# A mixer step reordered: a large product between any two doubling levels, two POOL products a step earlier, a load halved

**Profiler page.** One profiled execution on the slowest core, in us unless ns is written; L12 is line 12 of the kernel. 1 busy time (PEld: TensorE's weight loads), 2 busy tenths in 40 slices (PEclk: granted clock), 3 DMA queues, 4 the chain that ended last, 5 costly groups with the idle time before them and its releaser, 6 DMA issues. The chain is left out here.

```text
span 3279.3 us, 88789 instructions
## 1 busy us (share of the span) xinstructions
PE 2515.6 (77%) x36484; PEld 1881.5 (57%) x36484; DVE 2281.7 (70%) x4343; ACT 1064.2 (32%) x2085; POOL 1322.7 (40%) x1009
## 2 busy tenths in 40 slices
PE   5564588888888888888887888861139999999998
PEld 2221255555555555555555555551139888898887
DVE  5444467777777777677777767657946878778785
ACT  4453143434334343434434343430011212212121
POOL 3555233333433333343434333311005565655655
PEclk8877699999899989989889998975569999999999
DMA  5777432323223232323223232213074453544443
GB/s 155 217 215 211 115 92 64 105 58 99 70 80 89 64 105 64 105 58 93 76 72 97 64 105 58 70 47 56 0 80 97 104 116 87 123 100 106 106 94 53
DMA packets 232546, 309.15 MB, mean 94 GB/s; under 512 B 50992, under 2 KB 170752, under 8 KB 230048
## 3 DMA queue, kind: packets, MB, share of 16 engines
q1 hardware_dynamic: 203552, 252.71, 28.6%
q0 software_dynamic: 28672, 51.46, 8.0%
HBM read 186.48 MB, written 107.15 MB: 90 GB/s over the span
## 5 line engine op out<-in xcount | busy, mean ns | idle before, releaser
L1237 POOL TENSOR_TENSOR x<-tt,hpm 128x512 f32<-128x512 f32 x320 | 382.7, 1217 | 597.7 <-DVE tt L1020 575.7
L1885 ACT ACTIVATE logits<-xb,b 128x512 f32<-128x512 f32 x256 | 168.0, 687 | 632.8 <-PE xb L1742 502.5
L1058 DVE TENSOR_TENSOR KG<-KG,full 128x512 f32<-128x512 f32 x192 | 168.8, 879 | 200.7 <-PE lv L755 102.1
L1759 PE MATMUL xb<-w_high,h_high 128*128 128x256 f32 x1024 | 292.2, 285 | 0.0
L1759 PE MATMUL xb<-w_high,h_low 128*128 128x256 f32 x1024 | 289.7, 283 | 0.0
L1759 PE MATMUL xb<-w_low,h_high 128*128 128x256 f32 x1024 | 289.7, 283 | 0.0
L1020 DVE SCALAR_TENSOR_TENSOR tt<-pj,col,bam 128x512 f32<-128x512 f32 x320 | 224.8, 743 | 82.3 <-PE pj L718 74.9
L131 POOL TENSOR_TENSOR w_low<-w,w_high 128x2048 fp32r<-128x2048 f32 x32 | 155.3, 4853 | 270.9 <-DVE w_high L127 259.4
L755 PEld LDWEIGHTS lv<-RF,KG 64*32 64x32 f32 x16384 | 163.3, 114 | 163.4 <-issue 162.9
L755 PE MATMUL lv<-RF,KG 64*32 64x32 f32 x16384 | 181.3, 212 | 90.2 <-DVE accm L1046 50.8
L1920 POOL DMA_INDIRECT out_dram<-out_rows,token x128 | 214.1, 1673 | 62.9 <-issue 37.2
(11 more groups left out here) (242 smaller groups left out, 5886.7 us busy)
## 6 DMA issues: line engine op xcount, KB each, us to landing
hs<-scratch_loT SPq DMA_DIRECT2D x64, 640.0 KB, 8.1
scratch_table<-tbl SPq DMA_DIRECT2D x32, 544.0 KB, 3.3
x<-in_x_dram SPq DMA_DIRECT2D x32, 512.0 KB, 5.1
scratch_hT<-hp SPq DMA_DIRECT2D x32, 512.0 KB, 5.8
hpm<-scratch_hT SPq DMA_DIRECT2D x32, 512.0 KB, 6.2
xm_in<-in_x_dram SPq DMA_DIRECT2D x32, 512.0 KB, 6.8
mb<-scratch_mod SPq DMA_DIRECT2D x32, 512.0 KB, 4.4
scratch_table<-mb SPq DMA_DIRECT2D x32, 512.0 KB, 5.3
```

The lines of the kernel that those rows point to most:

```text
L1058: nc.vector.tensor_tensor(K4[:, :, 0, :], K4[:, :, 0, :], f2[:, :, 1:2].to_broadcast([P, n, L]), ALU.mult)
L1237: nc.gpsimd.tensor_tensor(x5[:, slot, c, :], tt[:, (2 * s + c) % T_RING, :], hp[:, row.odd, c, 1:T + 1], ALU.add).then_inc(x5_done.sem, 1)
L1759: last = nc.tensor.matmul(xb.tile(f"Y{j}")[:, (k % 2) * C:(k % 2 + 1) * C], h[:, f, k * P:(k + 1) * P].bitcast(F32R), w[:, f, :].bitcast(F ...
L1885: xb.drain(nc.scalar.activation(h_raw[:, f // 2 % 2, f % 2, :], xb.tile(f"H{g}{f}")[:, 0:TB], ACT.Gelu, bias=b1[:, mid.odd, f:f + 1]), f"H ...
```

**Timings so far.**

| | before |
|---|---|
| median of 3 runs | 3292.12 us (3286.14 to 3299.06) |
| profiled execution, its own time | 3281.14 us |
| its span in the trace | 3279.3 us |
| busy over the span: PE, DVE, ACT, POOL | 2515.6, 2281.7, 1064.2, 1322.7 us |
| POOL additions x<-tt,hpm, 320 | 382.7 us busy |
| PE level scores lv<-RF,KG, 16384 | 181.3 us busy |

**Reference program.**

```python
h = _layernorm(x) * (1 + ca) + sa
b_a = x_last - h                                    # x_last: h one token earlier
lo = jnp.tanh((h + b_a * miu_x) @ A).reshape(5, B * T, 32)
miu = jnp.einsum('smk,skc->smc', lo, Bp).reshape(5, B, T, C) + lam
w_in, k_in, v_in, r_in, g_in = h[None] + b_a[None] * miu
w = td_miu + jnp.tanh(w_in @ tdA) @ tdB
k = k_in @ Wk.T * jnp.exp(jnp.minimum(w, 0.0))
v, r, g = v_in @ Wv.T, r_in @ Wr.T, jnp.tanh(g_in @ Wg1) @ Wg2
# per head, over the tokens:
#   y_t[i] = sum_j r_t[j] * (S[i,j] + u[j]*k_t[j]*v_t[i])
#   S[i,j] = S[i,j]*exp(w_t[j]) + k_t[j]*v_t[i]
yn = (y - y.mean(head)) / sqrt(y.var(head) + eps) * gamma + beta
x = x + ga * ((yn * g) @ Wo.T)
h = _layernorm(x) * (1 + cb) + sb                   # then RMS norm, router, 16 experts
```

**Modification.** The order of the work inside one step of the mixer is changed on all engines; the arithmetic is the same.

- PE: the new order of a step is miu W, miu K, transposes of `fin`, sums of squares, logits, level 2, tdA, miu V, tdB, level 4, K, level 8, RB, miu R, V, level 16, miu G, R, r32, WO, r64, G1, G2, KT, then level 1, KV and Y as before. Before, it was transposes, miu W, sums of squares, level 2, logits, miu K, level 4, tdA, miu V, level 8, tdB, K, level 16, RB, miu R, V, r32, WO, miu G, G2, R, r64, G1, KT.
- DVE and ACT: their work follows that order; on DVE the blend of G stands between level 16 and level 32, and the first doubling of `cur` stands behind `msr`, its merge behind the state S.
- POOL: `ba` is computed a step ahead, for `nxt` in place of `cur`, and `WoG` for `mid` in place of `old`; the addition on h2 is four instructions of 256 columns in place of one of 1024.
- The LoRA rows hs are loaded once, to 64 partitions; ACT copies them to the other 64. Loads of hT and x wait for level 2 and level 8.

```diff
@@ pool, step
                 if cur:
                     need(pool, acc_copied, cur, back=2)
                     settle(pool, keep)
                     nc.gpsimd.memset(acc[:, cur.odd, :, :], 0.0).then_inc(acc_zero.sem, 1)
-                    need_dma(pool, h_in, cur)
-
-                    pj.wait_drained(pool, cur, "miu41", back=1)
-                    for c in range(CT):
-                        last = nc.gpsimd.tensor_tensor(ba[:, c, :], hp[:, cur.odd, c, 0:T], hp[:, cur.odd, c, 1:T + 1],
-                                                       ALU.subtract)
-                    last.then_inc(ba_done.sem, 1)
-                if old:
-
-                    need_dma(pool, x_in, old)
-                    tl.wait_filled(pool, old, "WO1", back=1)
-                    nc.gpsimd.tensor_tensor(WoG[:, :, :], Wo[:, :, :], mb[:, old.odd, GA:GA + 1, :].to_broadcast([P, CT, C]),
-                                            ALU.mult).then_inc(wog_done.sem, 1)
...
+                if cur:
+                    add(cur, S_G)
                 if old:
                     need(pool, var_done, old)
                     nc.gpsimd.tensor_tensor(rstd[:, :], var[:, :], half[:, :], ALU.pow).then_inc(rstd_done.sem, 1)
-                if cur:
-                    add(cur, S_G)
+                if nxt:
+                    need_dma(pool, h_in, nxt)
+
+                    pj.wait_drained(pool, nxt, "miu41", back=1)
+                    for c in range(CT):
+                        last = nc.gpsimd.tensor_tensor(ba[:, c, :], hp[:, nxt.odd, c, 0:T], hp[:, nxt.odd, c, 1:T + 1],
+                                                       ALU.subtract)
+                    last.then_inc(ba_done.sem, 1)
                 if old:
                     need(pool, h2a_done, old)
-                    nc.gpsimd.tensor_tensor(h2[:, :, :], h2[:, :, :], mb[:, old.odd, SB:SB + 1, :].to_broadcast([P, NC, C]),
-                                            ALU.add).then_inc(h2_done.sem, 1)
+                    for q in range(NC):
+                        last = nc.gpsimd.tensor_tensor(h2[:, q, :], h2[:, q, :], mb[:, old.odd, SB, :], ALU.add)
+                    last.then_inc(h2_done.sem, 1)
+                if mid:
+                    need_dma(pool, x_in, mid)
+                    tl.wait_filled(pool, mid, "WO1", back=1)
+                    nc.gpsimd.tensor_tensor(WoG[:, :, :], Wo[:, :, :], mb[:, mid.odd, GA:GA + 1, :].to_broadcast([P, CT, C]),
+                                            ALU.mult).then_inc(wog_done.sem, 1)
+                if old:
                     need(pool, msr_done, old)
                     nc.gpsimd.tensor_tensor(rr[:, :], msr[:, :], half[:, :], ALU.pow).then_inc(rr_done.sem, 1)
@@ vector, end of the step
-                if cur:
-
-                    pj.wait_filled(dve, cur, "lv1_1")
-                    double(cur, 1)
-                    need(dve, acc_zero, cur)
-                    merge(cur, "lv1_", 1)
-
                 if old:
                     need(dve, ms_done, old)
                     nc.vector.tensor_scalar(msr[:, :], ms[:, :], 1.0 / C, RMS_EPS, ALU.mult, ALU.add)\
                       .then_inc(msr_done.sem, 1)
-                if mid:
-
+                if cur:
+                    pj.wait_filled(dve, cur, "lv1_1")
+                    double(cur, 1)
+                if mid:
                     lv.wait_filled(dve, mid, "KV")
...
+                if cur:
+                    need(dve, acc_zero, cur)
+                    merge(cur, "lv1_", 1)
@@ sync
                 src = dram["loT"].rearrange("h k (s b r) -> b (h k) s r", s=NS, b=NB)[row.n]
-                for k in range(2):
-                    sp.dma_start(hs[2 * LR * k:2 * LR * (k + 1), :, :], src).then_inc(H_in.sem, 16)
+                sp.dma_start(hs[0:2 * LR, :, :], src).then_inc(H_in.sem, 16)
@@ scalar, behind the squares of old
+                if nxt:
+                    need(act, H_in, nxt)
+                    nc.scalar.activation(hs[2 * LR:P, :, :].bitcast(F32R), hs[0:2 * LR, :, :], ACT.Copy)\
+                      .then_inc(twice_done.sem, 1)
```

More of the change, by code:

```diff
@@ L606, in mixer @@
                    [0, 1, 2, 0, 1, 2, 0, 1, 2, 0, 1, 2, 0, 1, 2, 1, 2, 0, 1, 2, 0, 1, 2])
-        lv = Banks(ctx, nc, 3, 3, [f"{job}{o}" for job in ("lv2_", "lv4_", "lv8_", "lv16_", "r32_", "G2", "r64_",
-                                                           "KT") for o in range(2)] + ["KV", "Y0", "Y1"], "lv",
-                   [0, 1, 2, 0, 1, 2, 0, 1, 2, 0, 1, 2, 0, 1, 2, 1, 0, 1, 2])
+        lv = Banks(ctx, nc, 3, 3, [f"{job}{o}" for job in ("lv2_", "lv4_", "lv8_", "lv16_", "r32_", "r64_", "G2",
+                                                           "KT") for o in range(2)] + ["KV", "Y0", "Y1"], "lv")
         tl = Banks(ctx, nc, 6, 2, ["XT0", "XT1", "SS", "LG", "RB0", "RB1", "WO0", "WO1"], "tl")
@@ L618, in mixer @@
         h_in = [sig(f"mx_h_in{k}") for k in range(2)]
-        H_in = sig("mx_H_in", 2, 16)
+        H_in, twice_done = sig("mx_H_in", 1, 16), sig("twice_done")
         x_in = [sig(f"mx_x_in{k}", 2) for k in range(2)]
@@ L662, in load_h @@
                 src = dram["loT"].rearrange("h k (s b r) -> b (h k) s r", s=NS, b=NB)[row.n]
-                for k in range(2):
-                    sp.dma_start(hs[2 * LR * k:2 * LR * (k + 1), :, :], src).then_inc(H_in.sem, 16)
+                sp.dma_start(hs[0:2 * LR, :, :], src).then_inc(H_in.sem, 16)
             def step(nxt, cur, mid, old, fin):
                 if nxt:
+                    if mid:
+                        lv.wait_filled(sp, mid, "lv2_1")
                     need(sp, x5_done, nxt, back=2)
+                    settle(sp, keep)
                     sp.dma_start(hp[:, nxt.odd, :, 1:T + 1], dram["hT"][nxt.n].rearrange("(c p) t -> p c t", p=P))\
@@ L672, in step @@
                 if mid:
+                    lv.wait_filled(sp, mid, "lv8_1")
                     tl.wait_drained(sp, mid, "WO1", back=2)
+                    settle(sp, keep)
                     sp.dma_start(x[:, mid.odd, :, :], ins["x"][mid.n].rearrange("(c p) d -> p c d", p=P))\
@@ L714, in miu @@
                 if s == 0:
-                    need(pe, H_in, row)
+                    need(pe, twice_done, row)
                 for c in range(CT):
@@ L760, in step @@
             def step(nxt, cur, mid, old, fin):
+                if cur:
+                    miu(cur, S_W)
+                if cur:
+                    miu(cur, S_K)
                 if fin:
@@ L772, in step @@
                         tl.pass_over(pe, None, old, job)
-                if cur:
-                    miu(cur, S_W)
                 if old:
@@ L783, in step @@
                     tl.fill(last, "SS")
-                if mid:
-                    need(pe, upd_done, mid, 1)
-                    diagonal(mid, "lv2_")
                 if fin:
@@ L797, in step @@
                     tl.pass_over(pe, None, old, "LG")
-                if cur:
-                    miu(cur, S_K)
                 if mid:
-                    need(pe, upd_done, mid, 2)
-                    diagonal(mid, "lv4_")
+                    need(pe, upd_done, mid, 1)
+                    diagonal(mid, "lv2_")
                 if cur:
@@ L807, in step @@
                     miu(cur, S_V)
-                if mid:
-                    need(pe, upd_done, mid, 3)
-                    diagonal(mid, "lv8_")
                 if cur:
@@ L824, in step @@
                         pj.fill(last[g], f"tdB{g}")
+                if mid:
+                    need(pe, upd_done, mid, 2)
+                    diagonal(mid, "lv4_")
+                if cur:
                     need(pe, x5_done, cur, 4)
@@ L829, in step @@
                 if mid:
-                    need(pe, upd_done, mid, 4)
-                    diagonal(mid, "lv16_")
+                    need(pe, upd_done, mid, 3)
+                    diagonal(mid, "lv8_")
                 if old:
@@ L851, in step @@
                         pj.fill(last, f"V{j}")
+                if mid:
+                    need(pe, upd_done, mid, 4)
+                    diagonal(mid, "lv16_")
+                if cur:
+                    miu(cur, S_G)
+                if cur:
+                    need(pe, x5_done, cur, 8)
+                    for c in range(CT):
+                        project(cur, f"R{c}", Wr, S_R, c * P, (c + 1) * P)
                 if mid:
@@ L925, in step @@
                     project_narrow(cur, "G1b", Wg1, S_G, P)
+                if mid:
+                    pj.wait_drained(pe, mid, "G1b")
+                    for g in range(2):
+                        lv.wait_free(pe, mid, f"G2{g}")
+                    for c in range(CT):
+                        for g in range(2):
+                            nc.tensor.matmul(lv.tile(f"G2{g}")[:, c * (T // 2):(c + 1) * (T // 2)], Wg2[:, c * P:(c + 1) * P],
+                                             tg[:, mid.odd, g * (T // 2):(g + 1) * (T // 2)], start=(c == 0), stop=False,
```

(56 more changed lines are left out.)

**Effect.** Slower: a run takes 2.3% more time than it did.

The changed kernel takes 3371.74 us (median of 4 runs, 3358.33 to 3377.46) against 3294.8 us of the kernel before on the same chip: ratio 1.0231, 95% interval 1.019 to 1.0272, some 77 us slower. The forecast was 3204 us.

A forecast was written before the change was run, and what follows sets the result against it. The prediction took the chain through PE and DVE, level by level, and the output's second normalization to bound the step. Gains less msr's charge net 3 us in some 30 steps, about 90 us: 3204 us, range 3135 to 3272.

The forecast's parts named there:

- gains of 4.2 us a step: Mixer step: about 2 us from ba and WoG, 1.2 us from miu W and K, 1 us from big products between levels.
- msr charged at 1.2 us a step: DVE ahead of the first doubling: waiting for POOL's addition and ACT's squares, plus moved contention, costs 1.2 us a step.
- The slower case: Squares reach msr 4 us later, delaying DVE, S and last Y products: 1 us more a step, about 3325 us; slower 0.07.
- About 2 us off the path from ba and WoG: Step's end: four tbl operations fall from 4.24 us to 2 us or less without POOL's contention, about 2 us off.
- 1.2 us from the products miu W and miu K: PE, ahead of transposes waiting for tbl: of waits of 2.2 us (tbl) and 2.3 us (blends) a step, 1.2 us gained.
- 1 us from large products between the levels: Doubling levels: shorter DVE waits for scores (6 us a step) and PE waits and late issue (2.8 us); 1 us counted.
- The LoRA load and its copy off the path: LoRA rows: the halved load was not waited for, and its ACT copy has slack behind the squares; no gain counted.

**Why the prediction was wrong.**

The main cause of the slower time is that msr, the scaled sum of squares of the second normalization, was put ahead of the first doubling on the vector engine. msr waits for POOL's addition on h2 and ACT's squares; in order behind it stand the doubling, the carried state S, PE's last Y products (R against S) and the next step. Moving msr alone behind S took the changed kernel from a ratio of 1.0231 to 1.0083 of the kernel before, 1.48 of 2.31 points or about 49 of 76 us (0.0148 and 0.0231 of 3295). msr put ahead of the first doubling in the kernel before made that one 0.91% slower.

That is not the larger part of the miss. The forecast added up gains of 4.2 us a step, charged 1.2 us for msr and expected 3 us less; the step became 2.56 us longer, 57.07 to 59.63. msr's place, 1.70 us by the move behind S, was under-charged by 0.5 us. With it moved the step was still 0.86 us longer than before, so the 4.2 us of gains came out as a loss of about 0.9 us. The step of the forecast that failed is counting the shortened waits and operations as time off the path: other waits between PE, DVE and POOL took their place.

Step by step:

- **msr charged at 1.2 us a step, as DVE already idled 4.50 us there.** Right in kind, too small. The 4.50 us was one long instance: from 600 to 2000 us the wait ahead of the first doubling, then for its scores, was 76.0 us in 24 steps, 3.2 us each. It became a wait for the squares, 111.2 us in 24, 4.6 us each. The squares were hardly later, 5.83 us behind the start of h2's product in place of 5.41; but in the new order the scores came sooner, 3.40 us behind it in place of 4.33, and without msr ahead of it the doubling could start then: with msr behind S it starts 3.61 us behind h2's product, in place of 5.96. In the old order the same placement delayed it by the 1.2 us charged, from 4.40 to 5.60. The slower case was named with the wrong condition (squares 4 us later) and priced at 3325 us.
- **About 2 us off the path from ba and WoG, two operations of POOL, leaving the step's start.** This step failed. The four operations that write the normalized tokens tbl did fall, from 4 x 1125 to 4 x 477 ns, 2.6 us a step. But with POOL's new order alone the kernel before took 1.0042 of its time, in place of some 60 us less. POOL's work met the first doubling instead (its last product went from 679 to 1222 ns) and delayed S; msr to the end of tbl fell by 2.6 us, the stretch ahead of it rose by 0.7, and the stretch from tbl to the logits by 2.3, since PE then set the start of the step. The Trainium skill, SBUF — State Buffer, "Who interferes with whom", says that a vector instruction with two inputs in SBUF contends with a GpSimd instruction that reads SBUF; the trace agrees, with 1222 against 679 ns for such a product. In the changed kernel this product took 682 ns, as it stood behind msr; with msr behind S it took 960.
- **1.2 us from the products miu W and miu K ahead of the transposes that wait for tbl, the normalized tokens.** This failed too. PE's wait for tbl went to 0.0, as argued, but the logits now stood ahead of level 2, and DVE waited 93.1 us in 24 steps for them, 3.9 us each. With the scores and the doubling of level 2 put back ahead of the logits, the wait moved to the levels and the kernel took 1.0312 of the time before, more than the 1.0231 of the change: PE's chain of products sets that stretch, not the order of DVE's waits.
- **1 us from large products between the levels.** Not seen: DVE's wait for scores was 56.4 us in 500 us, 54.2 before. 28.6 of it is now ahead of level 32, where R stands, in place of 27.0 ahead of level 64. A large product there also waits for DVE's own blend: R's eight products took 88.8 us in 24 steps before, without a wait, and 111.2 us in 23 steps after, with 24.0 us of waits for that blend (600 to 2000 us).
- **The LoRA load and its copy off the path.** Held in the changed kernel: the copy takes 2.34 us, and no row shows PE waiting for it from 1000 to 1500 us. It has no slack beyond that: with msr behind S, PE waited 10.3 us for it from 600 to 2000 us.

The second normalization shortened, 9.35 to 6.44 us from the second addition of xm (input plus output product) to h2's product, as R's and G's work moved ahead of the output product WO; the stretch before it, from the end of tbl, grew from 33.9 to 40.7 us. Moving R back behind WO returned 2.6 us there and lost 2.7 us as DVE waited for ACT's xh; with xh moved ahead as well, 1.8 us returned there and 1.7 us were lost between h2's product and the end of tbl.

Left open: about 0.8% stays with msr behind S. POOL's order cost some 0.4% by itself in the old order; the rest was not isolated, and R's products and their waits are only a candidate. Nor was msr's old place tried in the new order, or the late S separated from the slower PE behind it. What msr's place costs also hangs on the rest: with R behind WO its move behind S changed the ratio only from 1.0255 to 1.0249, and with xh moved as well from 1.0236 to 1.0183.

**What to carry to other kernels.**

In this kernel an operation on an in-order engine that waited for a chain through two other engines belonged behind work that was ready and that a third engine waited for, even though the engine was idle at that place before: that idleness was a wait for scores, and the same change brought the scores sooner. A contention taken from one place must be followed to where the moved work lands, and the engine that sets the next start must be checked before its end counts as gained. Moving a product in one queue takes along the order of every queue behind it: R's move made DVE wait 2.7 us a step for ACT.

**What the runs showed of the hardware.**

The products of PE behind the gap at S were slow or fast with the gap before them. From 600 to 2000 us, behind gaps of 3.87 to 4.16 us in the changed kernel the 24 Y products took 1.75 to 2.83 us in all 15 such steps; with msr behind S, behind gaps of at most 1.86 us, they took 1.53 us in all 25. In the mean of all steps that is 2.07 against 1.53 us, so a late S costs twice: the delay, and the products after it. In one step after a gap of 4.16 us the stretch that followed ran at a granted clock of 0.53, near the 1.2 GHz level; in one after a gap of 1.85 us it ran at 1.00, the 2.4 GHz level. The length of the gap alone does not settle it: gaps of 2.98 us in the kernel before were followed by products of 1.53 us in some steps and 2.83 us in others, and the transposes further on took from 1.03 to 1.91 us with msr behind S too.
